# A new order of turns for the first layer of a two-layer recurrent and attention kernel

## The chip, the core and the metric

The kernel runs on one core of one Trainium2 chip. The metric is the device time of one execution in microseconds (us). The times of before are three runs of it; beside them stands one profiled execution, from which all durations below come.

## The reference, cut to what matters

Two layers are computed one after the other, each as `x + s * silu(g)` on normalised tokens.

```python
x = L0_attn_x                                  # (8, 256, 128)
xn = _layernorm(x)
s = _L0_attn_ref(xn, ...)                      # gated slot attention, 8 heads, 64 slots
g = _silu(_L0_ffn_ref(xn, ...))                # 16 experts, 8 chosen, and a shared one
x = x + s * g
xn = _layernorm(x)
s = _L1_attn_ref(xn, ...)                      # four encoder layers, linear attention
g = _silu(_L1_ffn_ref(xn, ...))                # two layers of local attention with an MLP
x = x + s * g
```

The gated slot attention of layer 0 is the recurrence below (`step1`, then a softmax over the slots, then `step2`); the kernel computes it in chunks of 8 tokens.

```python
hk = hk * jnp.exp(g_t)[:, :, None, :] + k_t[..., :, None] * s_t[..., None, :]
ok = jnp.einsum('bhk,bhkm->bhm', q_t, hk)
...
qv = jax.nn.softmax(ok, axis=-1)
...
hv = hv * jnp.exp(g_t)[..., :, None] + s_t[..., :, None] * v_t[..., None, :]
ov = jnp.einsum('bhm,bhmv->bhv', qv_t, hv)
```

## The kernel before

**Streams and turns.** Each engine's program is made of several generators, the streams, each of which issues a step and yields. A string of letters per engine, in the table `TURNS`, says which stream goes next; `turns` (L199) walks it. The order is thus written out by hand, step for step, and each engine works off its instructions in that order. An instruction whose semaphore isn't there yet holds all that stand behind it on its engine. The semaphores themselves are set in the steps and don't depend on the letters.

```python
def turns(order, **streams):
    for name in order:
        next(streams[name])
```

**Streams of layer 0.** The layer goes through 8 batches of 256 tokens, b = 0 to 7.

- `g`, slot attention. On TensorE (PE) for each batch: transposed tokens (`x_t`, L390), projections fg1, qk, kv (L398 to L409), forget gates (L417), `mid` and `decay` products (L429, L435), which need softplus of ScalarE (ACT, L684), near products (L448), spread products (L459), states (L479), their transposes (L492), the slots, and transposes for the read-out (L523, L531). VectorE (DVE) empties their banks: qk_t (L871), slot_w (L885), qk_near (L896), q_spread (L905), scans (L919), softmax (L924 to L933). The spread products reuse banks that qk_near has to empty.
- `r`, read-out of a batch that `g` has finished: on PE near_v (L550), the far products in two halves (L565; each half fills both banks of the stream, so the second waits until DVE has emptied the first), read (L579), the transpose of og (L586) and attn (L593). On DVE near_w (L956), far (L964), far_sum (L968), og_ms (L972 to L979), og (L982), silu (L985) and x1 (L992, L994). Between og_ms and og stands GpSimd's (POOL's) power, og_rms (L817), and ahead of silu a tanh of ACT that needs all sums of the batch.
- `m`, the experts: for e = 0 to 16 PE computes in e (L606, L607) and out e (L615); ACT takes a tanh (L737), DVE the hidden product (L1011, L1013), ACT weighs the output into `part` (L746), and POOL adds it to y (L829 for e = 0, L832 after; below, sum y7 is that of e = 7). ACT may weigh e only when the sum of e - 2 is done.
- `n` on DVE and POOL normalises the tokens of the next pair of batches; `c` on POOL clears a buffer.

PE and DVE take turns of `g` for batch b + 1 and of `r` and `m` for batch b side by side, so that one covers the waits of the others.

**Streams of layer 1 that run inside layer 0.** `p` on DVE and POOL normalises finished tokens for layer 1. `i` on POOL is layer 1's setup: its first step waits for `tables_loaded` and casts ident_b and window_b (L1599, L1600), its second waits for `enc_loaded` and adds one to e_row and bq (L1604, L1605). These loads are issued by SyncE in layer 0, behind the 16 DMAs that bring the values of batch 1 into kv_chunks:

```python
if b == 1:
    early.load_weights(sync, const1, wa, wf)
```

and the waiting step is

```python
pool.wait_ge(tables_loaded, N_TABLES)
pool.tensor_copy(ident_b[:], ident[:]).then_inc(masks, 1)
```

Their first users are in layer 1, behind 500 us.

Of the kernel before, what the change touches and what calls it, by code (L numbers as in the profile page):

```python
# [1054 lines left out]
def layer1(ctx, nc, x1, out, wa, wf, const, psum, early, over):  # L1055
# [626 lines left out]
    def on_vector(dve):  # L1682
# [204 lines left out]
        "ggrgrgrgrgrgrgwsrsrwrwxsxsxsxsxsxsxsxsxsxsxsxsxsxszzzzxxzzzz"),  # L1887
    "tensor": (
        "ggggggggggmmgmgggmmggmmggmmggmmggggggggmmmmgggrgggrmmggrmmmrgggmmgmgrmmgmmgmgmmgmgmmmrggmmmgmgggggggggmmmmgggr"
        "gggrggmmmrmrgggmmgmrmgmmgmmgmgmmgmgmmmmgrgmmgmgmmgggggmgggmmmmmggggggrggmmmmrrgggmmgmrgmmmgmmgmgmmmgrgmmmgmgmm"  # L1890
        "mmgrgmmgggmgmgmmgggmmmmmggggggrggmmmmrgggmmgmrgmmgmmgmgmmmmgrgmmmmggmmgmgmmmgggmgmgmmgggmmmrmmgggrgggrggmmmmrr"
        "gggmmgmrgmmmgmmgmgmmmgrgmmmgmgmmmmgrgmmgggmgmgmmgggmmmmmggggggrggmmmmrgggmmgmrgmmgmmgmgmmmmgrgmmmmggmmgmgmmmgg"
        "gmgmgmmgggmmrmmmgggrgggrggrmmrmrgggmgmmgmmgmmgmgmmgmgmmmmgrgmmmgmgmmmmggggggggmmmmrggsmssssmmssmmsssssrasmmsmm"
        "mrmsmmmmssmmmmssrsmmmmmmmmsmsrmssmmmmsmmmmxxrraasaxxxbxasxbxassssxbssxxbxaxaxssbsssbxxxsbaxxsxxbxssssxxssxxaxa"
        "xaxssabaassbsbbbasbbsaaxssxssxssxxabxbxbbssaasssaxaxxsbxxxsxbssssxssxxbaxxbxaxssxaassabsaasbbbsbaxxssxssxssxbb"
# [128 lines left out]
```

## Time and profile before

| | before |
|---|---|
| median of 3 runs | 1210.05 us (1206.33 to 1212.98) |
| the profiled execution's own time | 1206.74 us |
| its span | 1204.1 us |
| mean granted TensorE clock | 0.968 |
| PE busy | 1059.1 us (88%) |
| PEld (weight loads, beside PE) | 777.0 us (65%) |
| DVE busy | 958.6 us (80%) |
| ACT busy | 692.9 us (58%) |
| POOL busy | 583.8 us (48%) |
| the chain that ended last | PE 49%, DVE 26%, ACT 10%, issue 8%, POOL 3% |

The span runs from the first to the last instruction; the 2.6 us between it and the execution's own time lie around it. Busy times are sums over the whole span, in which layer 0 fills about the first 500 us and layer 1 the rest. An engine that is busy 80% of a stretch may still be what the others wait for at one place in it, so the shares say only where to look. The chain that ended last is followed back from the end, from each instruction to what released it; "issue" is time for which the profile shows no releaser.

### The profile page before, as it was taken

To read this page: it belongs to the slowest core of one execution; us is meant where nothing else is said; L and a number is where in the kernel's file an instruction comes from. 1 tells how busy PE (TensorE), PEld (TensorE's weight loads), DVE (VectorE), ACT (ScalarE), POOL (GpSimd) and SP (SyncE) were. 2 spreads that over 40 slices of the span, in tenths; PEclk is the share of its full clock that TensorE was granted. 3 is DMA by queue.
4 is the path that set the end of the run, shared out by engine and by line. 5 is a ranking of instruction groups with operands and counts; after the bars stand their busy time and mean duration, and the time that the engine had idled before them with its cause. 6 is when DMAs were issued, how large, how long until landed. Compare 5 with 4: busy or idle time off the path is not lost.

```text
span 1204.1 us, 26796 instructions
## 1 busy us (share of the span) xinstructions
PE 1059.1 (88%) x10016; PEld 777.0 (65%) x10032; DVE 958.6 (80%) x2142; ACT 692.9 (58%) x1724; POOL 583.8 (48%) x542
## 2 busy tenths in 40 slices
PE   4987998989999999698899899889988989997987
PEld 3665776767776777466656666466665655764664
DVE  2767778888878887889987977698796888779885
ACT  4362647474747464465666566556766657556453
POOL 3033232333233332747855667367665568275542
PEclk8998999999999999889989999899999999999999
DMA  5021000010001000100500000000000000000001
GB/s 180 2 65 53 12 2 23 2 24 2 15 2 24 2 15 2 36 15 18 176 6 8 13 12 10 3 12 12 10 12 3 13 12 10 3 11 12 19 22 36
DMA packets 25566, 27.25 MB, mean 23 GB/s; under 512 B 8496, under 2 KB 20288, under 8 KB 25440
## 3 DMA queue, kind: packets, MB, share of 16 engines
q1 hardware_dynamic: 25008, 24.77, 7.3%
q8 instruction: 81, 1.33, 0.4%
q10 hardware_dynamic: 432, 0.79, 0.2%
q14 instruction: 45, 0.37, 0.1%
HBM read 16.11 MB, written 2.10 MB: 15 GB/s over the span
## 4 chain that ended last, share of the span: by engine, by line
PE 49%; DVE 26%; ACT 10%; issue 8%; POOL 3%; another core or an unknown queue 1%; DMA 1%; POOLq 0%; SPq 0%; DVEq 0%; ACTq 0%
PE bank L615 4%; PE bank L1342 4%; PE bank L1314 4%; PE bank L606 4%; PE bank L607 3%; PE bank L1306 3%; PE bank L479 3%; ACT sim L1530 3%; PE bank L565 2%; PE bank L1449 2%; DVE l_sq L1787 2%; DVE norm L1783 1%; DVE l_sq L1793 1%; PE bank L459 1%
## 5 line engine op out<-in xcount | busy, mean ns | idle before, releaser
L832 POOL TENSOR_TENSOR y<-y,part 128x256 f32<-128x256 f32 x128 | 97.5, 762 | 231.2 <-ACT part L746 229.2
L746 ACT ACTIVATE part<-bank,mix 128x128 f32<-128x128 f32 x272 | 85.2, 370 | 89.5 <-PE bank L615 80.9
L1640 POOL TENSOR_TENSOR l_turned<-l_qk,l_rot 128x256 f32<-128x256 f32 x128 | 117.0, 945 | 14.1 <-ACT l_qk L1508 14.1
L1648 POOL TENSOR_TENSOR sim<-sim,sim_rec 128x1024 f32<-128x1024 f32 x32 | 60.6, 1897 | 99.6 <-DVE sim_rec L1824 99.6
L1644 POOL TENSOR_TENSOR rnorm<-norm,half_pow 128x16 f32<-128x16 f32 x32 | 105.9, 3308 | 2.6 <-DVE norm L1784 1.2
L1342 PE MATMUL bank<-l_w,l_h 128*128 128x512 f32 x192 | 93.0, 612 | 5.4 <-ACT l_h L1502 4.2
L615 PE MATMUL bank<-w_down_t,hid 128*128 128x128 f32 x544 | 89.8, 290 | 6.4 <-DVE hid L1013 5.5
L615 PEld LDWEIGHTS bank<-w_down_t,hid 128*128 128x128 f32 x544 | 76.7, 195 | 25.5 <-issue 15.7
L737 ACT ACTIVATE tanh_g<-bank 128x256 f32<-128x256 f32 x136 | 53.0, 389 | 65.4 <-PE bank L607 55.3
L1530 ACT ACTIVATE sim<-sim 128x128 f32<-128x128 f32 x256 | 75.2, 296 | 22.0 <-DVE sim L1818 21.9
L606 PE MATMUL bank<-xn_t,w_in_t 128*128 128x256 f32 x272 | 86.8, 401 | 0.2 <-issue 0.2
L607 PE MATMUL bank<-xn_t,w_in_t 128*128 128x256 f32 x272 | 82.2, 384 | 0.0
L1623 POOL TENSOR_TENSOR e_rstd<-e_var,half_pow 128x4 f32<-128x4 f32 x32 | 39.1, 1222 | 78.1 <-DVE e_var L1169 77.9
L1011 DVE SCALAR_TENSOR_TENSOR hid<-tanh_g,bank 128x256 f32<-128x256 f32 x136 | 55.7, 410 | 17.4 <-ACT tanh_g L737 16.4
L1783 DVE TENSOR_REDUCE norm<-l_sq 128x16 f32<-128x1024 f32 x32 | 38.9, 1216 | 36.3 <-ACT l_sq L1512 36.3
L1306 PE MATMUL bank<-e_h,e_w 128*128 128x512 f32 x128 | 63.1, 607 | 2.8 <-ACT e_h L1487 2.4
L1173 DVE TENSOR_SCALAR e_n<-x_enc,e_mom,e_rstd 128x128 f32<-128x128 f32 x128 | 61.7, 542 | 3.9 <-POOL e_rstd L1623 3.8
L1013 DVE TENSOR_TENSOR hid<-hid,bank 128x256 f32<-128x256 f32 x136 | 57.2, 420 | 4.7
L1342 PEld LDWEIGHTS bank<-l_w,l_h 128*128 128x128 f32 x192 | 32.7, 192 | 39.8 <-issue 17.8
L607 PEld LDWEIGHTS bank<-xn_t,w_in_t 128*128 128x128 f32 x272 | 52.8, 194 | 7.5
L1524 ACT ACTIVATE l_q_t<-bank 128x512 f32<-128x512 f32 x32 | 19.1, 595 | 60.2 <-PE bank L1352 60.2
L1441 PE MATMUL bank<-l_s,l_wm 128*128 128x512 f32 (+1 forms) x96 | 48.5, 618 | 5.3 <-ACT l_o L1562 3.9
(262 smaller groups left out, 2943.2 us busy)
## 6 DMA issues: line engine op xcount, KB each, us to landing
l_v<-l_v SPq DMA_DIRECT2D x32, 128.0 KB, 2.3
e_w<-L_attn_w SPq DMA_DIRECT2D x4, 768.0 KB, 7.2
w_in_t<-L_ffn_w_in SPq DMA_DIRECT2D x4, 512.0 KB, 5.9
kv_chunks<-kv SPq DMA_DIRECT2D x128, 16.0 KB
l_wm<-L_ffn_w SPq DMA_DIRECT2D x2, 789.0 KB, 8.3
l_w<-L_ffn_w SPq DMA_DIRECT2D x2, 768.0 KB, 9.5
w_down_t<-L_ffn_w_down SPq DMA_DIRECT2D x4, 256.0 KB, 6.4
e_row<-L_attn_row SPq DMA_DIRECT2D x2, 512.0 KB, 5.6
```

The costliest lines, as they stand in the source:

```text
L606: pe.matmul(M.tile(job)[:, 0:T], w_in_t[:, e, 0, :], h, start=True, stop=True)
L607: M.is_filled(pe.matmul(M.tile(job)[:, T:2 * T], w_in_t[:, e, 1, :], h, start=True, stop=True), job)
L615: last = pe.matmul(M.tile(job)[:, t * D:(t + 1) * D], hid[:, n % 2, t * P:(t + 1) * P], w_down_t[:, e, :], start=True, stop=True)
L746: last = act.activation(part[:, n % 2, t, :], M.tile(job)[:, t * D:(t + 1) * D], ACT.Copy, scale=mix[:, p, t, e:e + 1])
L832: ins = pool.tensor_tensor(y[:, p], y[:, p], part[:, n % 2], ALU.add)
L1173: last = dve.tensor_scalar(dst[:, t, :], x[:, t, :], mom[:, t, 0:1], rstd[:, t:t + 1], ALU.subtract, ALU.mult)
L1306: bank.is_filled(pe.matmul(bank.tile(job)[:], w1[:, k * P:(k + 1) * P], e["h"][:], start=True, stop=True), job)
L1342: Lo.is_filled(pe.matmul(Lo.tile(job)[:], l_h[:, t * P:(t + 1) * P], l_w[lf][:, a * INNER:(a + 1) * INNER], start=True, stop=True), job)
L1530: last = act.activation(sim[:, t, h, :], sim[:, t, h, :], ACT.Exp, accum_out=sim_sum[:, t, h:h + 1])
L1640: last = pool.tensor_tensor(turned[:, t, hs, to], qk[:, t, hs, src], by, ALU.mult)
L1644: pool.tensor_tensor(rnorm[:, t, :], norm2[:, t, :], half_pow[:], ALU.pow).then_inc(SL["rnorm"], 1)
L1648: pool.tensor_tensor(sim[:, t], sim[:, t], sim_rec[:, t].unsqueeze(2).to_broadcast([P, FH, P]), ALU.mult).then_inc(SL["weights"], 1)
```

## The change

Letters of the table are put in another order, those of layer 0 and of the layer 1 steps that run inside it; layer 1's own part of the table stays as it was. No function changes, and no wait. On POOL the two turns `i` move: they stood behind v_keep of batch 1 and behind the sum of expert 8 in batch 0, and stand now behind the last sum of batch 0. The rest moves turns of `r` in batches 1 to 5 against those of `m` and `g` (and `p`). One line of the table, before and after:

```diff
     "gpsimd": (
-        "connggmmmmmmngmgimrmimmmmmmmmmmggmmrmmmmmmmmmmmmmggmnmmmrmmmmmmmmmmmmmggmpmmmmmmmmrmmmmmmmmggmmmmrmmmmmmmmmmmm"
+        "connggmmmmmmngmgmrmmmmmmmmmiimmggmmrmmmmmmmmmmmmmggmnmmmrmmmmmmmmmmmmmggmpmmmrmmmmmmmmmmmmmggmmrmmmmmmmmmmmmmm"
...
```

By batches of PE's turns: batch 1, the second half of far goes ahead of in 4; batch 2, the first half goes ahead of out 1. In batches 3, 4 and 5 the first half goes ahead of out 1 and the second half ahead of the mid products; read goes ahead of the spread products in 3 and 5 and ahead of the mid products in 4; og_t and attn of batch 3 move from the head of batch 4 in between the state products of batch 3. DVE in batches 2 to 5 takes near_w ahead of the hidden product of e = 1; in 3 to 5 both halves of far and far_sum stand ahead of slot_w. POOL takes og_rms behind the sum of e = 3 in batch 3, and of e = 1 in batch 4. ACT's og_t of batch 3 moves along.

**POOL in batch 0**, from its second q_heads on (y is the experts' sum, og_rms the read-out's power; ident_b, window_b, e_row and bq are the setup of layer 1). The difference:

```order
 L832 TENSOR_TENSOR y<-y,part 128x256
 L811 COPY v_keep<-kv 128x256
+L832 TENSOR_TENSOR y<-y,part 128x256
+L817 TENSOR_TENSOR og_rms<-og_ms,half_pow 128x16
+L832 TENSOR_TENSOR y<-y,part 128x256 x9
 L1599 CAST ident_b<-layer_tables 128x128
 L1600 CAST window_b<-layer_tables 128x256
-L832 TENSOR_TENSOR y<-y,part 128x256
-L817 TENSOR_TENSOR og_rms<-og_ms,half_pow 128x16
-L832 TENSOR_TENSOR y<-y,part 128x256
 L1604 TENSOR_SCALAR e_row<-e_row 128x2x128
 L1605 TENSOR_SCALAR bq<-e_col 128x2
```

The sum y7, og_rms and the sum y8 no longer stand behind the cast of ident_b; all four setup instructions stand behind the last sum of batch 0.

**PE in batch 3**, from out 0 to the spread products of batch 4 (L565 is one half of far, L579 read, L429 the mid products, L459 spread). Before:

```order
L615 MATMUL bank<-w_down_t,hid 128x128 x2
L606 MATMUL bank<-xn_t,w_in_t 128x256
L607 MATMUL bank<-xn_t,w_in_t 128x256
L565 MATMUL bank<-v_state,slot_q_t 64x128 x16
L429 MATMUL bank<-softplus,tables 128x512 x2
L435 MATMUL bank<-tables,softplus 128x32 x8
...
L615 MATMUL bank<-w_down_t,hid 128x128 x2
L565 MATMUL bank<-v_state,slot_q_t 64x128 x16
L459 MATMUL bank<-qk_t,tables 64x256 x8
```

Now:

```order
L565 MATMUL bank<-v_state,slot_q_t 64x128 x16
L615 MATMUL bank<-w_down_t,hid 128x128 x2
L606 MATMUL bank<-xn_t,w_in_t 128x256
L607 MATMUL bank<-xn_t,w_in_t 128x256
L565 MATMUL bank<-v_state,slot_q_t 64x128 x16
L429 MATMUL bank<-softplus,tables 128x512 x2
L435 MATMUL bank<-tables,softplus 128x32 x8
...
L615 MATMUL bank<-w_down_t,hid 128x128 x2
L579 MATMUL bank<-v_keep,near_w 64x16 x32
L459 MATMUL bank<-qk_t,tables 64x256 x8
```

The first half of far stands one output and one input of the experts earlier, the second half ahead of the mid products, and read takes the second half's old place.

**DVE in batch 3**, between the hidden product of e = 3 and the first q_spread (L964 far, L968 its sum, L885 slot_w, L896 qk_near, L972 to L979 og_ms). Before:

```order
L1013 TENSOR_TENSOR hid<-hid,bank 128x256
L885 SCALAR_TENSOR_TENSOR to_mid<-tanh_f,to_mid 128x512 x2
L896 TENSOR_TENSOR qk_near<-bank,tables 128x256 x4
L1011 SCALAR_TENSOR_TENSOR hid<-tanh_g,bank 128x256
L1013 TENSOR_TENSOR hid<-hid,bank 128x256
L964 TENSOR_TENSOR far<-bank,tables 128x4x128
L905 TENSOR_TENSOR q_spread<-bank,tables 128x512 x2
```

Now:

```order
L1013 TENSOR_TENSOR hid<-hid,bank 128x256
L964 TENSOR_TENSOR far<-bank,tables 128x4x128 x2
L968 TENSOR_REDUCE far_sum<-far 128x128
L885 SCALAR_TENSOR_TENSOR to_mid<-tanh_f,to_mid 128x512 x2
L896 TENSOR_TENSOR qk_near<-bank,tables 128x256 x4
L1011 SCALAR_TENSOR_TENSOR hid<-tanh_g,bank 128x256
L1013 TENSOR_TENSOR hid<-hid,bank 128x256
L972 TENSOR_TENSOR og<-bank,far_sum 128x256
L975 TENSOR_TENSOR og<-og,den 128x256
```

Two evictions of far and its sum now stand ahead of slot_w and qk_near, and og_ms stands ahead of q_spread.

## Rows read from the trace of the kernel before

**Rows 1.** Windows view, 250 to 300 us: busy us (xcount) by engine, PEclk, DMA share, GB/s.

```profile
250.00:300.00 50.00, 47.24 (x600) 36.38 (x602) 42.55 (x101) 29.83 (x72) 17.78 (x21) 1.00 0.06 15
```

**Rows 2.** The windows view around the stall, finer stretches; same columns.

```profile
85.00:90.00 5.00, 2.09 (x21) 1.13 (x20) 0.00 (x0) 1.92 (x6) 1.61 (x4) 1.00 0.75 248
...
95.00:98.00 3.00, 2.21 (x18) 1.19 (x19) 2.24 (x7) 0.00 (x0) 0.79 (x2) 0.50 0.04 14
```

**Rows 3.** Timeline of PE: start us, length us, instruction [idle before <-releaser].

```profile
86.50 0.59 PE L607 MATMUL bank<-xn_t,w_in_t 128*128 128x256 f32 x2
95.79 1.99 PE L459 MATMUL bank<-qk_t,tables 64*64 64x256 f32 x16 [8.70 <-DVE qk_near L896]
97.71 0.69 PE L586 MATMUL bank<-tables,og 128*128 128x128 f32 x2
98.19 1.06 PE L615 MATMUL bank<-w_down_t,hid 128*128 128x128 f32 x4
...
100.63 1.09 PE L459 MATMUL bank<-qk_t,tables 64*64 64x256 f32 x16
101.65 0.71 PE L615 MATMUL bank<-w_down_t,hid 128*128 128x128 f32 x4
102.20 0.60 PE L606 MATMUL bank<-xn_t,w_in_t 128*128 128x256 f32 x2
...
103.16 0.67 PE L479 MATMUL bank<-kv_chunks,to_mid 64*64 64x128 f32 x16
```

**Rows 4.** Timeline of DVE over the same stretch and at batch 0's end; same columns.

```profile
81.50 0.18 DVE L979 TENSOR_SCALAR og_ms<-og_ms 128x16 f32<-128x16 f32 x1
...
92.64 0.94 DVE L982 TENSOR_TENSOR og<-og,og_rms 128x256 f32<-128x256 f32 x1 [9.64 <-POOL og_rms L817]
93.50 1.48 DVE L885 SCALAR_TENSOR_TENSOR to_mid<-tanh_f,to_mid 128x512 f32<-128x512 f32 x2
94.90 1.40 DVE L896 TENSOR_TENSOR qk_near<-bank,tables 128x256 f32<-128x256 f32 x4
...
115.48 0.42 DVE L985 SCALAR_TENSOR_TENSOR silu_y<-silu_y,y 128x256 f32<-128x256 f32 x1 [0.23 <-ACT silu_y L768]
```

**Rows 5.** Timeline of POOL over the same stretch and behind batch 0; same columns.

```profile
88.39 0.30 POOL L1599 CAST ident_b<-layer_tables 128x128 bf16<-128x128 f32 x1 [12.73 <-DMA lnf_b<-L_attn_lnf_b]
...
88.99 0.72 POOL L832 TENSOR_TENSOR y<-y,part 128x256 f32<-128x256 f32 x1
89.67 2.93 POOL L817 TENSOR_TENSOR og_rms<-og_ms,half_pow 128x16 f32<-128x16 f32 x1
92.57 0.72 POOL L832 TENSOR_TENSOR y<-y,part 128x256 f32<-128x256 f32 x1
93.49 1.42 POOL L1604 TENSOR_SCALAR e_row<-e_row 128x256 f32<-128x256 f32 x1 [0.19 <-DMA e_w<-L_attn_w]
...
128.19 0.40 POOL L829 COPY y<-part 128x256 f32<-128x256 f32 x1 [13.20 <-ACT part L746]
```

**Rows 6.** Timeline of ACT, the expert sum that POOL adds next; same columns.

```profile
79.78 0.61 ACT L746 ACTIVATE part<-bank,mix 128x128 f32<-128x128 f32 x2
```

**Rows 7.** DVE's groups by form, 150 to 300 us: busy us, mean ns | idle before.

```profile
L964 DVE TENSOR_TENSOR far<-bank,tables 128x512 f32<-128x512 f32 x8 | 5.3, 685 | 1.7 <-PE bank L565 1.7
L968 DVE TENSOR_REDUCE far_sum<-far 128x128 f32<-128x1024 f32 x4 | 4.9, 1218 | 0.3
...
L982 DVE TENSOR_TENSOR og<-og,og_rms 128x256 f32<-128x256 f32 x3 | 1.3, 420 | 0.3 <-POOL og_rms L817 0.3
```

**Rows 8.** Timeline of PE in batch 2, the second half of the far products.

```profile
200.90 2.03 PE L565 MATMUL bank<-v_state,slot_q_t 64*64 64x128 f32 x32 [1.48 <-DVE far L964]
```

**Rows 9.** Waits of PE, 131 to 500 us: us in total, times, longest.

```profile
PE bank L565 <- DVE far L964: 3.0, 2, 1.5
PE bank L398 <- ACT xn_t L649: 2.8, 5, 0.7
PE bank L429 <- ACT softplus L684: 2.6, 2, 1.3
```

More of the change, by code:

```diff
@@ L1889 @@
         "ggggggggggmmgmgggmmggmmggmmggmmggggggggmmmmgggrgggrmmggrmmmrgggmmgmgrmmgmmgmgmmgmgmmmrggmmmgmgggggggggmmmmgggr"
-        "gggrggmmmrmrgggmmgmrmgmmgmmgmgmmgmgmmmmgrgmmgmgmmgggggmgggmmmmmggggggrggmmmmrrgggmmgmrgmmmgmmgmgmmmgrgmmmgmgmm"
-        "mmgrgmmgggmgmgmmgggmmmmmggggggrggmmmmrgggmmgmrgmmgmmgmgmmmmgrgmmmmggmmgmgmmmgggmgmgmmgggmmmrmmgggrgggrggmmmmrr"
-        "gggmmgmrgmmmgmmgmgmmmgrgmmmgmgmmmmgrgmmgggmgmgmmgggmmmmmggggggrggmmmmrgggmmgmrgmmgmmgmgmmmmgrgmmmmggmmgmgmmmgg"
+        "gggrggmrmmmrgggmmgmrmgmmgmmgmgmmgmgmmmmgrgmmgmgmmgggggmgggmmmmmggggggrggmmrmmrgggmmgmrgmmmgmmgmgmmmgrgmmmgmgmm"
+        "mmgrgmmgggmgmgmmgggmmmmmggggggrggmmrmmrgggmmgmrgmmmgmmgmgmmmgrgmmmgmgmmmmgrgmmgggmgmgmmgggmmmmmggggggrggmmrmmr"
+        "rgggmmgmgmmgmmgmgmmmmgrgmmmgmgmmmmgrgmmgggmgmgmmgggmmmmmggggggrggmmrmmrgggmmgmrgmmmgmgmgmmmmggmmmmggmmgmgmmmgg"
         "gmgmgmmgggmmrmmmgggrgggrggrmmrmrgggmgmmgmmgmmgmgmmgmgmmmmgrgmmmgmgmmmmggggggggmmmmrggsmssssmmssmmsssssrasmmsmm"
@@ L1902 @@
         "mmmmmmmmmmmmmggggmgmmgggmgmmgggggmgmgggmmmgggmmmmmmmmmmmmrmmmmmmmmmmgggmgmmmgmmgggmgmmgggggmgmgggmmmgggmmmmmmm"
-        "mmmmmmmmmmmmmmmgggmgmmmgmmgggmmrgggmgggmgmgggmmmgggmmmmmmmmmmmmrmmmmmmmmmmgggmgmmmgmmgggmgmmgggggmgmgggmmmgggm"
+        "mmmmmrmmmmmmmmmmgggmgmmmgmmgggmgmmgggggmgmgggmmmgggmmmmmmmmmmmmrmmmmmmmmmmgggmgmmmgmmgggmgmmgggggmgmgggmmmgggm"
         "mmmmmmmmmmmmmmmmmmmmmgggmgmmmgmmgggmrgmggmgggmggggmmmgggmmmmmmmmmmmmmmmrmmmmmmmmgggggmgggmmgmgsmsssssmsssssmmm"
@@ L1916 @@
         "nnnrgggggmmggmggmmggmggmggmggmmgggggmmnrrnggrrmrrrrrmrgggmggmmggmggmmggmggrmrggmmmmmgggggmmrrggrrrrrrrmmgrggmm"
-        "ggmggmggmmggmmggmggmgmggggmrmrmgmgmmrrnnrrrrmmrrgggmrgmggmgmrggmmggmmggmmggmmgmggggmrmrmgmgmmrrpprrrmmgggmrggr"
-        "mggmrmggmmrggmgmgmggmmrmgmggggmrmrmggmmmrrnrrrrmmrrgggmrgmggmgmrggmmggmmggmmggmmgmggggmrmrmgmgmmrrpprrrmmgggmr"
-        "ggrmggmrmggmmrggmgmgmggmmrmgmggggrmrmmggmrrmmrrrrrrrmgggmmggrmggmggmmggmmggmmggmmgggggmomqqassssmrmrmasmmrsmms"
+        "ggmggmggmmggmmggmggmgmggggmrmrmgmgmrrmnnrrrrmmrrgggmrgmggmgmrggmmggmmggmmggmmgmggggmrmrmgmgmrrmprrprmmrrrgggmr"
+        "gmggmgmrggmmggmmggmmggmmgmggggmrmrmgmgmrrmnrrrrrrmmrgggmggmrggmmggmmggmmggmmggmmgmggggmrmrmgmgmrrmprrprmmrrrgg"
+        "gmrgmggmgmggmmggmgmgmggmmrmgmggggrmrmmggmrrmmrrrrrrrmgggmmggrmggmggmmggmmggmmggmmgggggmomqqassssmrmrmasmmrsmms"
         "rspmrmrrmmpsmmsmmsmrrsmmrmrmqmrsrrabaabasspasxpaaqsbssbbxbasxbaxsbbassxxxsbbxbsssxsaaasssbbsabssasxaabbasxaaxs"
```

## The prediction

> **What bounds the kernel now.** I read the windows first. In a settled stretch of the first layer TensorE (PE) is busy 47.24 of 50 us at full granted clock, VectorE (DVE) 42.55, ScalarE (ACT) 29.83 and GpSimd (POOL) 17.78 [rows 1]. The order of turns can therefore win there only what PE stands idle, under 3 us in 50, and DVE, at 85%, is the next to run out. The stretch around 90 us is another matter: PE is busy 2.09 of 5 us from 85, and after it the granted clock is 0.50, which is the lower of its two levels, 1.2 instead of 2.4 GHz [rows 2].
>
> Then I followed that hole back. PE ends its last matmul at 86.50 + 0.59 = 87.09 and starts the next, the first spread product of batch 1, at 95.79, after 8.70 us of waiting for qk_near of DVE [rows 3]. DVE had its og_ms ready at 81.50 + 0.18 = 81.68, and then stood 9.64 us in front of the og of batch 0, waiting for og_rms of POOL. Behind that og in DVE's order stand slot_w (L885) and qk_near (L896), which batch 1 needs [rows 4]. POOL had everything for og_rms at 81.68, but an in-order engine was held by something else: it stood 12.73 us at the cast of ident_b, a setup step of the second layer, for the DMAs of tables that SyncE issues late. Only at 88.39 could it go on: expert sum y7 at 88.99, og_rms at 89.67 for 2.93 us [rows 5]. So a DMA that the first layer doesn't need stops, through POOL and DVE, the engine that bounds it.
>
> **The change, part by part.**
>
> 1. *The two setup steps of POOL move behind the sixteenth sum of batch 0.* Sum y7 waits then for its part alone, which ACT has at 79.78 + 0.61 = 80.39 [rows 6]; it lasts 0.72 and ends near 81.1. og_rms starts at 81.68 + about 0.1 for the handover, lasts 2.93, and ends near 84.7, where it ended at 92.60 before. DVE's og starts 0.04 after it, as before: 84.7 for 92.64, **7.95 us earlier**. slot_w and qk_near follow at the same lengths, and the spread product, 95.79 before, can start at 87.84. PE is free at 87.09, so of the 8.70 about 0.75 stays as a wait.
> 2. *The clock.* From 95.79 to the second spread product at 100.63 PE takes 4.84 us. The same kinds of step at full clock, start to start right behind: a spread product 101.65 - 100.63 = 1.02; an expert's output 102.20 - 101.65 = 0.55; an expert's input 103.16 - 102.20 = 0.96; the og transpose took 98.19 - 97.71 = 0.48 at half clock, so 0.24 to 0.48 [rows 3]. Together 2.77 to 3.01, take 2.9: **1.95 us** more, if the clock stays up. It was 1.00 until PE stood still [rows 2], and the wait that stays is 0.75; later in the same layer PE waits of this size leave rows 1 at 1.00. If it fell all the same the term is 0; it can't be more than 2.1. The second spread product then stands at 90.7, 9.9 us earlier. DVE keeps up: from qk_near (1.40) it owes one hidden product of 0.8, and can take the spread results near 89.2, beside PE's own steps.
> 3. *What the two steps cost in the new place.* They wait for nothing: the tables were there at 88.39 and the encoder's weights at 93.49 [rows 5], while the new place lies just ahead of the silu of batch 0, at 115.48 - 9.9 = 105.6 [rows 4]. POOL was idle there for 13.20 us up to its next sum, at 128.19 [rows 5], so what is queued behind the steps isn't late. But their longest piece, 1.42 us on e_row, now lies beside DVE's silu and x1 of batch 0, with scans for PE behind them. The nearest row of such a neighbourhood: DVE's og at 92.64 took 0.94 beside POOL's sum at 92.57, against 0.42 on the mean elsewhere [rows 4, 5, 7], 0.52 more. Bounds: 0 (the two never meet) and 1.9 (0.5 for one meeting and 1.42 for a whole e_row). I take **-0.5**, the one meeting that a row shows. The Trainium skill ("SBUF — State Buffer", section "SBUF: two separate sides") has a rule that speaks against this move: a DVE operation with two inputs in SBUF and a GpSimd one that reads SBUF lock each other out for the whole instruction. The trace agrees: the sum ends at 93.29, 0.65 us after og began, and 0.65 + 0.42 = 1.07 is near the 0.94 of an og that sat it out. By that rule the price here would be one full e_row, 1.4 to 1.9 instead of 0.5; it is a rival below.
> 4. *Batches 2 to 5: the far products of the read-out.* PE stands 1.48 us before the second half in batch 2, for DVE to empty the banks of the first [rows 8]; there are two such waits, 3.0 in all, and two of 1.3 for ACT's softplus, 2.6 in all [rows 9]. The change puts the first half one expert's output and input earlier (0.55 + 0.96), and in batches 3 and 5 puts the second half, 2.03 us of work, in front of the softplus wait. DVE takes near_w before a hidden product so that banks are free, and its tokens' normalisation behind far. In batches 3 and 5 the 1.3 is covered, but the second half has now itself to wait for two evictions of 0.69 [rows 7], part of it open: +0.9 each. In batches 2 and 4 the 1.48 shrinks by what DVE is ahead, about a third: +0.5 each. Sum +2.8.
> 5. *What these batches give back.* In batch 4 the read product comes ahead of the mid products and needs a bank that DVE empties after its first eviction, 0.69, more than the wait saved leaves open: -0.2. The attn product of batch 3 no longer fills the wait for xn_t at the head of batch 4; there were five of these, 0.7 at most, and the filled one was shorter by 0.4 [rows 9]: -0.4. Sum of parts 4 and 5: **+2.2**. Upper bound: all of 3.0 + 2.6 goes, 5.6. Lower bound: each of the four batches turns one eviction into a new wait, 4 x 0.69 = -2.8.
> 6. *The rest.* Batch 1's far product moves one step within PE work that nothing waits for; og_rms, og and the og_t and attn steps of batches 3 and 4 move earlier by turns. Cover: ACT is idle 40% there. If that cover were gone, one step of og_t, 0.4, would show. I take 0. The second layer's turns are untouched, and start when the first is done.
>
> Sum: 7.95 + 1.95 - 0.5 + 2.2 = **11.6 us**. The span of 1204.1 becomes 1192.5, and the profiled execution's 1206.74 becomes 1195.1. Its own time lies 3.3 under the median of the three runs, 1210.05; against that median the forecast is 1198.4, say **1198**. About 0.5%, 6 us, is what a measurement of this kernel can tell from no change, and the three runs lie 6.7 apart.
>
> **Rivals.**
>
> - *The lock decides* (part 3 by its upper bound): silu or x1 of batch 0 waits for all of e_row. For it: the og of 0.94. Against it: DVE needs ACT's tanh first, so the pieces may miss each other. With 1.9 in place of 0.5 the gain is 10.2, so 1199.8. Chance 0.12. (This is the case of the rule of the Trainium skill, page "SBUF — State Buffer", section "SBUF: two separate sides".)
> - *The batches give nothing*: DVE, at 85%, now has far, its sum and og_ms ahead of slot_w and turns PE's old waits into new ones, at the lower bound. 7.95 + 1.95 - 0.5 - 2.8 = 6.6, so 1203.4. For it: DVE is the next to run out [rows 1]. Against it: batch 2 already runs in nearly this order, with 1.48 as its longest wait. Chance 0.09.
> - *The stall stays under another name*, and the change does not do what it says: og_rms is late for another reason, or the freed clock falls all the same and DVE's chain of og, slot_w, qk_near sets the pace. Then at most half of part 1 comes: 4 us, 1206. Against it: og_ms and the part are there at 81.68 and 80.39, both some 8 us ahead of their use. Chance 0.05.
> - *Slower than before*: in batches 2 to 5 all that now stands ahead of slot_w on DVE lies open on PE. Two evictions of 0.69 and a sum of 1.22 are 2.6, and the og_ms group that batch 4 adds about 2; taken as 4.6 in each of four batches that is 18.4. Less the 9.4 of parts 1 to 3 it is 9 us slower, 1219. It decides from 9.4 / 4 = 2.4 us a batch on. Against it: PE has expert products between, which do not need slot_w. Chance 0.03.
> - *The forecast itself*: 0.71.
>
> **How the numbers follow.** The likeliest case gives 1198. Its own bounds are 0 to 1.95 for the clock, the 1.9 of part 3, and -2.8 to 5.6 for the batches, which won't all fall on one side. Short falls of the granted clock come elsewhere too, one more or one fewer is worth some 2 us, as part 2 shows. Down to 1191 takes in the batches' upper bound and a fall fewer; up to 1204 takes in the lock and batches that give nothing. Outside lie the stall that stays, the slower case, and the edge of the runs' own scatter. Faster by over 0.5%: the forecast, the lock and most of the batches' case, 0.71 + 0.12 + 0.07 = 0.90. Within 0.5%: 0.07. Slower: 0.03.
>
> **What would show it.** In the profile after, POOL's longest idle for a DMA is gone and og_rms of batch 0 stands near 81.8, not 89.67. The wait of PE for qk_near falls from 8.70 to under 1 us, and the granted clock stays 1.00 between 85 and 100 us. The first expert step of each later batch comes some 10 us earlier, rising to about 12 by batch 6; waits of PE for softplus fall under 1 us in all. Wrong would be: a wait above 3 us for DVE before 100 us; a shift at batch 6 under 8, or one that grows and is lost again in the second layer; DVE's silu of batch 0 lasting over 1 us (then the lock's case).

## The result and the profile after

| | before | after |
|---|---|---|
| median | 1208.81 us (11 runs, 1200.84 to 1213.84) | 1196.14 us (11 runs, 1190.55 to 1208.17) |
| ratio | 1 | 0.9908 (95%: 0.9882 to 0.9933) |
| the profiled execution's own time | 1206.74 us | 1190.96 us |
| its span | 1204.1 us | 1188.9 us |

The change is 0.9% faster; forecast were 1198 us and 1191 to 1204. Over eleven runs the median of before is 1208.81, in place of the 1210.05 of the three that were known.

The head of the page of after, and of its chain of waits:

```profile
span 1188.9 us, 26796 instructions
...
PE 1055.1 (89%) x10016; PEld 772.5 (65%) x10032; DVE 958.0 (81%) x2142; ACT 692.8 (58%) x1724; POOL 583.9 (49%) x542
...
PE 51%; DVE 26%; ACT 9%; issue 7%; POOL 3%; another core or an unknown queue 1%; DMA 1%; POOLq 0%; SPq 0%; DVEq 0%; ACTq 0%
```

The same instructions are busy for about as long (PE 1055.1 us for 1059.1, DVE 958.0 for 958.6). What went is idle time. The windows around the former stall (busy us of PE, PEld, DVE, ACT, POOL, then granted clock, DMA share, GB/s):

```profile
85.00:90.00 5.00, 5.00 (x50) 3.28 (x42) 4.73 (x11) 1.99 (x6) 0.73 (x1) 1.00 0.95 357
...
95.00:98.00 3.00, 3.00 (x33) 2.44 (x32) 2.52 (x5) 1.45 (x5) 0.70 (x2) 1.00 0.01 3
```

Where PE was busy 2.09 of 5 us it is busy all 5, and the clock that was 0.50 between 95 and 98 us is 1.00, against [rows 2]. The DMAs of the second layer's tables are still there (share 0.95, for 0.75 before); they only stop nobody. PE's timeline, against [rows 3]:

```profile
83.06 0.59 PE L607 MATMUL bank<-xn_t,w_in_t 128*128 128x256 f32 x2
84.70 1.09 PE L459 MATMUL bank<-qk_t,tables 64*64 64x256 f32 x16 [1.05 <-DVE qk_near L896]
...
87.63 1.09 PE L459 MATMUL bank<-qk_t,tables 64*64 64x256 f32 x16
...
106.14 2.17 PE L492 MATMUL bank<-tables,k_state 128*128 128x128 f32 x16 [2.03 <-DVE k_state L919]
```

PE still waits for qk_near, 1.05 us for 8.70, and needs 87.63 - 84.70 = 2.93 us up to the second spread product, in place of 4.84. DVE's, against [rows 4]:

```profile
81.74 0.95 DVE L982 TENSOR_TENSOR og<-og,og_rms 128x256 f32<-128x256 f32 x1 [2.18 <-POOL og_rms L817]
82.61 1.28 DVE L885 SCALAR_TENSOR_TENSOR to_mid<-tanh_f,to_mid 128x512 f32<-128x512 f32 x2
83.82 1.40 DVE L896 TENSOR_TENSOR qk_near<-bank,tables 128x256 f32<-128x256 f32 x4
...
102.48 0.42 DVE L985 SCALAR_TENSOR_TENSOR silu_y<-silu_y,y 128x256 f32<-128x256 f32 x1 [0.23 <-ACT silu_y L768]
102.82 0.37 DVE L1016 TENSOR_SCALAR score<-score 128x32 f32<-128x32 f32 x1
...
104.67 1.22 DVE L919 TENSOR_TENSOR_SCAN k_state<-bank,chunk_decay 128x512 f32<-128x512 f32 x1
```

And POOL's, against [rows 5]:

```profile
78.78 2.93 POOL L817 TENSOR_TENSOR og_rms<-og_ms,half_pow 128x16 f32<-128x16 f32 x1 [1.02 <-DVE og_ms L979]
81.68 0.73 POOL L832 TENSOR_TENSOR y<-y,part 128x256 f32<-128x256 f32 x1
...
101.94 0.29 POOL L1599 CAST ident_b<-layer_tables 128x128 bf16<-128x128 f32 x1
...
102.56 1.07 POOL L1604 TENSOR_SCALAR e_row<-e_row 128x256 f32<-128x256 f32 x1
```

og_rms starts at 78.78, as soon as og_ms is there, and DVE's og follows it at once. The setup steps stand behind the sum of expert 16, at 101.94, and wait for nothing. The og took 0.95 us again, beside the same sum of POOL.

The profiled spans differ by 15.2 us. To compare stages I take PE's own marks: the transpose of batch 1's tokens (L390) and the routing product (L622) of each batch, start to start. The first mark lay at 64.53 us before and at 61.09 after; 3.44 us of the 15.2 are thus won ahead of anything that was moved. In the other executions it lay anywhere between 60.49 and 66.02 us, and I count it as no part of the change.

| stretch, us | before | after | setup turns only | setup turns put back | behind sum 8 |
|---|---|---|---|---|---|
| batch 1's transpose to batch 1's routing | 48.84* | 39.28 | 39.28 | 49.63* | 40.20 |
| batch 1 | 70.94 | 71.15 | 71.16 | 70.94 | 70.93 |
| batch 2 | 62.23* | 60.14 | 60.64 | 60.15 | 62.20* |
| batch 3 | 59.57 | 59.33 | 60.14 | 59.33 | 60.15 |
| batch 4 | 60.50 | 60.95 | 61.94* | 64.18* | 60.48 |
| batch 5 | 60.46 | 59.31 | 60.45 | 59.32 | 60.37 |
| batch 6 | 68.00* | 68.18* | 68.25* | 68.23* | 67.00 |

A batch runs from its routing to the next one's. A star marks a stretch in which the granted clock fell to 0.50 for a while. The last three columns are experiments of the next section. Of after's gain 9.56 us lie in the first stretch, where PE stood still; batches 2 to 5 gave 3.03 us, but 1.6 of it is the clock's fall of before in batch 2 (62.23 for 60.64). From batch 6's end on, in the second layer, after took 709.5 us and before 709.0, so the gain isn't lost again there.

Batch 3 of before, 59.57, is shorter than in every other kernel with the same order there (60.14 or 60.15). The rows show why. With the setup turns alone moved, DVE's og_ms of batch 3 and a sum of POOL start together, and og_ms lasts as long as the sum; PE then waits for the scan behind it:

```profile
276.48 0.73 POOL L832 TENSOR_TENSOR y<-y,part 128x256 f32<-128x256 f32 x1 [3.67 <-ACT part L746]
276.49 0.75 DVE L979 TENSOR_SCALAR og_ms<-og_ms 128x16 f32<-128x16 f32 x1
278.51 0.67 PE L479 MATMUL bank<-kv_chunks,to_mid 64*64 64x128 f32 x16 [0.59 <-DVE k_state L919]
```

In before the same two steps start together again, og_ms lasts 0.17 us, and PE doesn't wait at that place:

```profile
285.92 0.76 POOL L832 TENSOR_TENSOR y<-y,part 128x256 f32<-128x256 f32 x1 [3.68 <-ACT part L746]
285.93 0.17 DVE L979 TENSOR_SCALAR og_ms<-og_ms 128x16 f32<-128x16 f32 x1
```

So the meeting cost 0.58 us on DVE and 0.57 us of the batch in those kernels, and before was spared it in this one execution. The rows don't tell why it came out the other way there. In batch 5 before has it too: og_ms took 0.75 us at 405.99, and PE then waited 0.87 us for the scan. In after neither og_ms lies beside a sum (at 259.51 and 379.78, 0.17 us each).

### The profile page after: what moved, and what is told of

It is laid out like the page before. It is cut to its first block, busy times and chain, and to the rows that moved or that the text cites. A ratio compares the mean times of both kernels' runs of the same rounds, so it can differ in the third digit from the quotient of the medians.

```text
span 1188.9 us, 26796 instructions
## 1 busy us (share of the span) xinstructions
PE 1055.1 (89%) x10016; PEld 772.5 (65%) x10032; DVE 958.0 (81%) x2142; ACT 692.8 (58%) x1724; POOL 583.9 (49%) x542
## 4 chain that ended last, share of the span: by engine, by line
PE 51%; DVE 26%; ACT 9%; issue 7%; POOL 3%; another core or an unknown queue 1%; DMA 1%; POOLq 0%; SPq 0%; DVEq 0%; ACTq 0%
PE bank L615 4%; PE bank L1342 4%; PE bank L1314 4%; PE bank L606 4%; PE bank L607 3%; PE bank L479 3%; PE bank L1306 3%; ACT sim L1530 2%; PE bank L565 2%; PE bank L1449 2%; DVE l_sq L1787 2%; DVE sim_max L1812 2%; DVE norm L1783 2%; DVE l_sq L1793 2%; PE bank L1441 1%
## 5 line engine op out<-in xcount | busy, mean ns | idle before, releaser
L1648 POOL TENSOR_TENSOR sim<-sim,sim_rec 128x1024 f32<-128x1024 f32 x32 | 60.6, 1897 | 99.6 <-DVE sim_rec L1824 99.6
L1352 PE MATMUL bank<-layer_tables,l_qk 128*128 128x128 f32 x256 | 37.1, 290 | 19.2 <-DVE l_qk L1795 19.2
```

## The experiments

Every kernel computes the whole of the reference. Marks and columns are those of above.

**The setup turns alone.** On the kernel before:

```diff
     "gpsimd": (
-        "connggmmmmmmngmgimrmimmmmmmmmmmggmmrmmmmmmmmmmmmmggmnmmmrmmmmmmmmmmmmmggmpmmmmmmmmrmmmmmmmmggmmmmrmmmmmmmmmmmm"
+        "connggmmmmmmngmgmrmmmmmmmmmiimmggmmrmmmmmmmmmmmmmggmnmmmrmmmmmmmmmmmmmggmpmmmmmmmmrmmmmmmmmggmmmmrmmmmmmmmmmmm"
```

> The kernel before with one part of the change: the two setup turns of GpSimd stand behind the last expert sum of batch 0, all else as before. My theory (tables' DMA holds GpSimd, it holds VectorE's og, that holds TensorE): the wait of TensorE for qk_near falls from 8.70 to about 1 us and the granted clock stays 1.00 around 90 us, together 9.5 us, so 0.992 of before. From the first spread product of batch 1 on every batch is as long as before. Rival (the gain of the whole change comes from the reordered far, read and og steps in batches 2 to 5, and the setup wait was hidden by them or comes back later): under 3 us, 0.998 or more.

Measured: 1198.83 us, 0.9912 of before (0.9881 to 0.9943). PE in the place of the stall:

```profile
89.64 1.09 PE L459 MATMUL bank<-qk_t,tables 64*64 64x256 f32 x16 [1.05 <-DVE qk_near L896]
...
92.56 1.09 PE L459 MATMUL bank<-qk_t,tables 64*64 64x256 f32 x16
```

The wait is 1.05, the second spread product follows 2.92 us later, and the first stretch is 39.28 us as in the whole change. The theory stands: this one move is nearly all of the gain (0.9912 for 0.9908 of the whole change). The rival, that batches 2 to 5 carry it, allowed under 3 us.

**The setup turns put back** into the changed kernel:

```diff
     "gpsimd": (
-        "connggmmmmmmngmgmrmmmmmmmmmiimmggmmrmmmmmmmmmmmmmggmnmmmrmmmmmmmmmmmmmggmpmmmrmmmmmmmmmmmmmggmmrmmmmmmmmmmmmmm"
+        "connggmmmmmmngmgimrmimmmmmmmmmmggmmrmmmmmmmmmmmmmggmnmmmrmmmmmmmmmmmmmggmpmmmrmmmmmmmmmmmmmggmmrmmmmmmmmmmmmmm"
```

> The changed kernel with the two setup turns of GpSimd put back to their old places; the orders of batches 1 to 5 stay changed. My theory: the wait of TensorE before 96 us is back with 8 to 9 us and the low clock after it, and the whole is only 1 to 3 us faster than before, 0.998. In the stages: batches 2 to 5 together 1 to 3 us shorter than before, as in the changed kernel. Rival (the batches carry the gain): 8 us or more faster, 0.993 or less.

Measured: 1208.93 us, 0.9999 of before (0.9973 to 1.0026). PE:

```profile
92.08 1.99 PE L459 MATMUL bank<-qk_t,tables 64*64 64x256 f32 x16 [8.96 <-DVE qk_near L896]
...
97.17 1.37 PE L459 MATMUL bank<-qk_t,tables 64*64 64x256 f32 x16
```

The wait is back with 8.96 us, the step behind it takes 1.99 again, and the two spread products are 5.09 us apart. The rival is excluded. What batches 2 to 5 bring can't be told from no change in the times: 0.998 lies inside the interval. It shows in the lengths of the single batches alone. Their sum over batches 2 to 5, 242.98 us for 242.76 of before, is not the 1 to 3 us less that I expected: a fall of the clock in batch 4 ate it in this execution (64.18 for 60.95):

```profile
315.00:319.00 4.00, 3.06 (x42) 2.08 (x41) 2.92 (x5) 3.96 (x6) 0.00 (x0) 1.00 0.13 25
319.00:323.00 4.00, 4.00 (x66) 3.44 (x65) 3.76 (x8) 0.43 (x2) 0.72 (x1) 0.58 0.12 23
323.00:327.00 4.00, 4.00 (x14) 2.45 (x13) 2.14 (x6) 2.17 (x4) 2.67 (x1) 0.56 0.03 6
```

PE is busy all the time between 319 and 327 us, at a clock of 0.58 and 0.56. The wait close ahead of it is the bank wait before read that the changed order has there:

```profile
318.87 2.97 PE L579 MATMUL bank<-v_keep,near_w 64*64 64x16 f32 x64 [0.94 <-DVE far L964]
```

**The tables' DMA early, the turns old.** On the kernel before, in SyncE's part of slot attention:

```diff
-                if b == 1:
+                if b == 0:
                     early.load_weights(sync, const1, wa, wf)
```

> The kernel before, all turns as before, but SyncE issues the second layer's tables and weights behind the value DMAs of batch 0 instead of batch 1, so that they have landed long before the setup turns. My theory says that the lateness of the DMA is the cause, not the place of the turns: the same gain as moving the turns, 8 to 10 us (0.992), and GpSimd's 12.7 us of idle at ident_b is gone while its order is the old one. Against it: 3.4 MB of loads now lie beside batch 0's own start, and if they delay its value DMAs up to 5 us come back. Rival (the place of the turns matters, by what they do beside VectorE, not by their wait): no gain, 1.00.

Measured: 1198.97 us, 0.9916 of before (0.9883 to 0.9949). POOL, in the old order:

```profile
72.53 0.40 POOL L811 COPY v_keep<-kv 128x256 f32<-128x256 f32 x1
72.88 0.29 POOL L1599 CAST ident_b<-layer_tables 128x128 bf16<-128x128 f32 x1
...
79.51 2.93 POOL L817 TENSOR_TENSOR og_rms<-og_ms,half_pow 128x16 f32<-128x16 f32 x1 [1.02 <-DVE og_ms L979]
...
83.11 1.04 POOL L1604 TENSOR_SCALAR e_row<-e_row 128x256 f32<-128x256 f32 x1
```

ident_b follows v_keep with no wait, og_rms comes when og_ms does, and the first stretch is 39.51 us. So it was the DMA's lateness that cost, and an order of turns with the wait in an innocent place is one cure, an earlier DMA another. Batch 0 did not suffer from the loads: the first mark lay at 61.82 us.

This kernel also prices the setup steps' new place, since it has them elsewhere. DVE from the silu of batch 0 to the scan:

```profile
103.43 0.43 DVE L985 SCALAR_TENSOR_TENSOR silu_y<-silu_y,y 128x256 f32<-128x256 f32 x1 [0.23 <-ACT silu_y L768]
103.78 0.17 DVE L1016 TENSOR_SCALAR score<-score 128x32 f32<-128x32 f32 x1
...
105.40 1.22 DVE L919 TENSOR_TENSOR_SCAN k_state<-bank,chunk_decay 128x512 f32<-128x512 f32 x1
```

That is 105.40 - 103.43 = 1.97 us, against 104.67 - 102.48 = 2.19 in after, where e_row lies beside it. The score step took 0.17 here and 0.37 there. With the steps in any other place batch 1 took 70.93 or 70.94 us, and with them behind the last sum 71.15 to 71.17, as long as DVE's order there was that of after: a price of 0.22 us.

**The setup turns behind the sum of expert 8**, so that og_rms is free and the sums from expert 9 on are not:

```diff
     "gpsimd": (
-        "connggmmmmmmngmgimrmimmmmmmmmmmggmmrmmmmmmmmmmmmmggmnmmmrmmmmmmmmmmmmmggmpmmmmmmmmrmmmmmmmmggmmmmrmmmmmmmmmmmm"
+        "connggmmmmmmngmgmrmiimmmmmmmmmmggmmrmmmmmmmmmmmmmggmnmmmrmmmmmmmmmmmmmggmpmmmmmmmmrmmmmmmmmggmmmmrmmmmmmmmmmmm"
```

> The kernel before, with the two setup turns behind the sum of expert 8 in batch 0: og_rms is free of them, the sums from expert 9 on are not. If only og_rms mattered, all of the 9.5 us comes. If an engine in order holds whatever stands behind, as my theory has it: the sum of expert 9 can't run before the encoder's weights are there (93.5 us), ScalarE's weighing of expert 11 waits for it, its bank isn't free, and TensorE stands some 3 to 5 us at an expert's input; 5 us of the 9.5 are gained, the rest is lost again at about 92 to 96 us.

Measured: 1198.14 us, a single run, so the time itself says little and the stretches are read. POOL, and ACT's weighing of expert 11:

```profile
85.60 0.29 POOL L1599 CAST ident_b<-layer_tables 128x128 bf16<-128x128 f32 x1 [2.81 <-DMA lnf_b<-L_attn_lnf_b]
...
89.98 0.87 POOL L1604 TENSOR_SCALAR e_row<-e_row 128x256 f32<-128x256 f32 x1 [3.74 <-DMA e_w<-L_attn_w]
...
91.01 1.59 POOL L832 TENSOR_TENSOR y<-y,part 128x256 f32<-128x256 f32 x2
```

```profile
91.83 0.63 ACT L746 ACTIVATE part<-bank,mix 128x128 f32<-128x128 f32 x2 [3.33 <-POOL y L832]
```

The sum of expert 9 runs at 91.01, and ACT's weighing stood 3.33 us, as expected; PE lost only 40.20 - 39.28 = 0.9 us. The expectation of 3 to 5 missed. PE began the input of expert 14 at 92.51, just as ACT had emptied its bank (91.83 + 0.63 = 92.46), and its matmuls before that ended at 92.45. I had not counted the work that stands between a part and its bank's next use.

**The setup turns behind og_rms**, one sum earlier, to test that reading:

```diff
     "gpsimd": (
-        "connggmmmmmmngmgimrmimmmmmmmmmmggmmrmmmmmmmmmmmmmggmnmmmrmmmmmmmmmmmmmggmpmmmmmmmmrmmmmmmmmggmmmmrmmmmmmmmmmmm"
+        "connggmmmmmmngmgmriimmmmmmmmmmmggmmrmmmmmmmmmmmmmggmnmmmrmmmmmmmmmmmmmggmpmmmmmmmmrmmmmmmmmggmmmmrmmmmmmmmmmmm"
```

> The kernel before, with the two setup turns right behind og_rms of batch 0, ahead of the sum of expert 8. Behind that sum (the run before this one of the same kind) the sum of expert 9 came 7.1 us late and TensorE lost only about 1 us, since a part may wait two experts before its bank is missed; I had expected 3 to 5. By that reading, the sum of expert 8 comes at 91 us instead of 81.7, ScalarE's weighing of expert 10 waits for it from 86.9 to 91.7, and its bank is missed at the expert input due at 89.2: TensorE stands about 3 us and the stretch from batch 1's token transpose to batch 1's routing is 42.5 us, against 39.3 in the changed kernel and 48.8 in the one before. Rival (the sums don't reach TensorE at all, the 1 us was something else): 39.3 to 40.2.

Measured: 1197.82 us, a single run again, the first stretch 103.91 - 60.49 = 43.42 us. POOL, ACT and PE:

```profile
84.09 0.29 POOL L1599 CAST ident_b<-layer_tables 128x128 bf16<-128x128 f32 x1 [2.99 <-DMA lnf_b<-L_attn_lnf_b]
...
88.71 0.87 POOL L1604 TENSOR_SCALAR e_row<-e_row 128x256 f32<-128x256 f32 x1 [3.98 <-DMA e_w<-L_attn_w]
...
89.74 2.46 POOL L832 TENSOR_TENSOR y<-y,part 128x256 f32<-128x256 f32 x3
```

```profile
90.56 0.62 ACT L746 ACTIVATE part<-bank,mix 128x128 f32<-128x128 f32 x2 [5.10 <-POOL y L832]
```

```profile
91.23 1.22 PE L606 MATMUL bank<-xn_t,w_in_t 128*128 128x256 f32 x2 [3.00 <-ACT part L746]
92.25 1.06 PE L607 MATMUL bank<-xn_t,w_in_t 128*128 128x256 f32 x2
```

PE stands 3.00 us at the input of expert 13, for ACT's part, as expected. The rest of the 4.1 us over 39.28 fits the clock, 0.50 around 92 to 94 us: that input takes 1.22 + 1.06, and did 0.60 + 0.59 on the same place of after. So the buffers between POOL and PE swallow nearly all of the lateness when the sums come 7 us late from expert 9 on (0.9 us lost), and pass on 3.0 us of it, with a fall of the clock behind, when the lateness begins at expert 8. Each of the two is one execution.

**Batch 4 ordered as batch 3.** On the changed kernel, three lines of `TURNS`, those of PE, POOL and DVE. On PE read goes from right behind the second half of far to behind out 3; on POOL og_rms goes from behind the sum of e = 1 to behind that of e = 3; on DVE the second eviction pair of far and far_sum go two hidden products later, og_ms goes from ahead of slot_w to behind qk_near and a hidden product, and og goes later with it:

```diff
-        "rgggmmgmgmmgmmgmgmmmmgrgmmmgmgmmmmgrgmmgggmgmgmmgggmmmmmggggggrggmmrmmrgggmmgmrgmmmgmgmgmmmmggmmmmggmmgmgmmmgg"
+        "gggmmgmrgmmgmmgmgmmmmgrgmmmgmgmmmmgrgmmgggmgmgmmgggmmmmmggggggrggmmrmmrgggmmgmrgmmmgmgmgmmmmggmmmmggmmgmgmmmgg"
...
-        "connggmmmmmmngmgmrmmmmmmmmmiimmggmmrmmmmmmmmmmmmmggmnmmmrmmmmmmmmmmmmmggmpmmmrmmmmmmmmmmmmmggmmrmmmmmmmmmmmmmm"
+        "connggmmmmmmngmgmrmmmmmmmmmiimmggmmrmmmmmmmmmmmmmggmnmmmrmmmmmmmmmmmmmggmpmmmrmmmmmmmmmmmmmggmmmmrmmmmmmmmmmmm"
...
-        "gmggmgmrggmmggmmggmmggmmgmggggmrmrmgmgmrrmnrrrrrrmmrgggmggmrggmmggmmggmmggmmggmmgmggggmrmrmgmgmrrmprrprmmrrrgg"
+        "gmggmgmrggmmggmmggmmggmmgmggggmrmrmgmgmrrmnrrrmmrrrgggmrgmggmgmrggmmggmmggmmggmmgmggggmrmrmgmgmrrmprrprmmrrrgg"
```

> The changed kernel with batch 4 ordered as its batch 3 is: read behind the expert's third output instead of ahead of the mid products, VectorE's second far pair, far_sum, og_ms and og where batch 3 has them, og_rms behind the sum of expert 3. My theory: the 0.95 us wait of TensorE for a bank before read and the 0.38 before the spread product are gone, batch 4 takes 60.0 us instead of 60.95, the next batches stay as they are: 1 us in the whole, too little for the times alone (0.999), to be read from the batch's length. Rival (the loss of batch 4 comes from its empty head, from which og_t and attn were taken, 0.74 against 0.30 us of wait for xn_t): 60.6 us or more.

The waits in batch 4 of after that it is about:

```profile
309.26 2.04 PE L579 MATMUL bank<-v_keep,near_w 64*64 64x16 f32 x64 [0.95 <-DVE far L964]
...
318.36 1.09 PE L459 MATMUL bank<-qk_t,tables 64*64 64x256 f32 x16 [0.38 <-DVE qk_near L896]
```

Measured: 1193.98 us, 0.9887 of before (0.9854 to 0.992). PE goes from the second half of far to the mid products without a wait:

```profile
306.69 2.04 PE L565 MATMUL bank<-v_state,slot_q_t 64*64 64x128 f32 x32
308.66 1.98 PE L429 MATMUL bank<-softplus,tables 128*128 128x512 f32 x4
```

Batch 4 took 59.77 us in place of 60.95, 1.18 less for the 1 expected; the rival wanted 60.6 or more. The other batches are the same within 0.02 up to batch 5. The times can't tell this kernel from after.

**DVE's last scans of batch 1 first**, ahead of silu and x1 of batch 0 and of the score step of batch 1 (L1016), on the changed kernel. In DVE's string "rmrgg" becomes "ggrmr":

```diff
-        "nnnrgggggmmggmggmmggmggmggmggmmgggggmmnrrnggrrmrrrrrmrgggmggmmggmggmmggmggrmrggmmmmmgggggmmrrggrrrrrrrmmgrggmm"
+        "nnnrgggggmmggmggmmggmggmggmggmmgggggmmnrrnggrrmrrrrrmrgggmggmmggmggmmggmggggrmrmmmmmgggggmmrrggrrrrrrrmmgrggmm"
```

> The changed kernel with VectorE's last two scans of batch 1 ahead of the silu, score and x1 steps of batch 0 and 1. My theory: TensorE waits 2.03 us for the k_state scan behind these steps, and that wait shrinks to under 0.3, while the score and mix come 2.4 us later, which ScalarE's tanh of expert 1 and then VectorE's hidden products feel; they lie ahead of the slots' softmax on VectorE, so half of it comes back: 1 us in batch 1. Rival (the chain silu, score, mix is what batch 1 needs): batch 1 is as long as before or longer, 71.1 us or more.

Measured: 1195.79 us, 0.9904 of before (0.9877 to 0.9932). PE's wait for the scan, and ACT's for the mix (the experts' weights):

```profile
110.07 2.17 PE L492 MATMUL bank<-tables,k_state 128*128 128x128 f32 x16 [1.58 <-DVE k_state L919]
```

```profile
114.76 0.38 ACT L737 ACTIVATE tanh_g<-bank 128x256 f32<-128x256 f32 x1 [1.87 <-DVE mix L1035]
```

The wait fell from 2.03 to 1.58 and not under 0.3, because the scan now waits for PE's own state product; and ACT's tanh waits 1.87 us for a mix that comes late. From batch 1's routing to the first transposes of its queries PE took 17.23 us (16.64 in after), and the batch 72.79, with a fall of the clock in it that begins behind those transposes. So 0.59 us are lost ahead of the fall, where 1 us of gain was expected. The rival stands: batch 1 needs silu, score and mix no later than the scans.

**DVE's moments behind far in batch 2**, on the kernel with batch 4 like batch 3. The turn `n` that computes the variances of the next tokens goes two turns later, behind both halves of far:

```diff
-        "ggmggmggmmggmmggmggmgmggggmrmrmgmgmrrmnnrrrrmmrrgggmrgmggmgmrggmmggmmggmmggmmgmggggmrmrmgmgmrrmprrprmmrrrgggmr"
+        "ggmggmggmmggmmggmggmgmggggmrmrmgmgmrrmnrrnrrmmrrgggmrgmggmgmrggmmggmmggmmggmmgmggggmrmrmgmgmrrmprrprmmrrrgggmr"
```

> The kernel with batch 4 ordered like batch 3, and in batch 2 VectorE's moments of the last tokens behind the two evictions of far instead of ahead of them. My theory: TensorE's 0.78 us wait for these evictions before the second half of far is gone, since they now start 1.5 us earlier than VectorE could; batch 2 takes 59.4 instead of 60.15 us, the rest is as it was: 0.7 us, too little for the times, which should be 0.988 of before. Rival (the moments' 1.5 us, now later, push far_sum and the hidden products, and the wait comes back at the mid products or the spread product): 60.0 or more.

In batch 2 of after PE had waited

```profile
187.61 2.04 PE L565 MATMUL bank<-v_state,slot_q_t 64*64 64x128 f32 x32 [0.78 <-DVE far L964]
```

and now goes on without:

```profile
191.61 2.04 PE L565 MATMUL bank<-v_state,slot_q_t 64*64 64x128 f32 x32
```

Batch 2 took 59.32 us for 60.15 of the kernel that it is built on, as expected. Measured: 1188.80 us, 0.9861 of before (0.9841 to 0.9881), the best of the kernels here. Against after's 0.9908 (0.9882 to 0.9933) the intervals just part. The batches account for 1.18 + 0.83 = 2.0 us of that, 0.17%. The rest I take for the clock: its five runs had a mean of 0.978 against 0.973 of after's eleven, which at the 8.5 us for 0.01 of the last section is 3.9 of the 6.7 us between the two means, and leaves 2.8. The experiment can't show more than the 2.0 of the batches.

## Why the prediction was right

*Part 1, the stall.* Forecast: og and the spread product 7.95 us earlier, a wait of 0.75 left. Measured from the first mark: the spread product at 95.79 - 64.53 = 31.26 before and 84.70 - 61.09 = 23.61 after, 7.65 us, with 1.05 left. Moving the DMA (same gain) and moving the turns back (no gain) show the chain DMA, POOL, DVE, PE from both ends.

*Part 2, the clock.* Forecast 1.95, measured 4.84 - 2.93 = 1.91.

*Part 3, the new place.* Forecast -0.5, measured -0.22. From the rule of the Trainium skill ("SBUF — State Buffer", section "SBUF: two separate sides"), by which a DVE operation with two inputs in SBUF and a GpSimd one that reads SBUF lock each other out for a whole instruction, the estimate was 1.4 to 1.9. Here e_row lay from 102.56 to 103.63 and was 1.07 us for 1.42. silu, begun 0.08 ahead of it, and x1, begun behind its end at 103.86, kept their 0.42, so neither had to sit it out. The score step, with one input, lay inside and grew by 0.20, but ended at 103.19, ahead of e_row's end; POOL's spans are rough, so this alone doesn't decide whether it was locked out for a part of e_row or slowed. Elsewhere a step of the same kind did last as long as the neighbour: og_ms, 0.75 beside a sum of 0.73, in the rows above. silu and x1 missed e_row, which was the argument against the rival; the rule itself isn't refuted by it. The one meeting that I took from the og of before did not happen, and a smaller one did.

*Parts 4 and 5, the batches.* Forecast +2.2. From stretches without a fall of the clock: batch 2, 60.64 to 60.14, +0.5 as forecast. Batch 5, 60.36 to 59.31, +1.05 for 0.9 (from before's own 60.46 it is 1.15). Batches 3 and 4 must be taken together, since the og_t and attn products of batch 3 moved from the head of 4 into 3: 60.14 + 60.48 = 120.62 to 59.33 + 60.95 = 120.28, +0.34, where 0.9 + 0.5 - 0.2 - 0.4 = 0.8 was forecast. The 60.14 is the length that the other kernels with the old order have; against this trace's 59.57 + 60.50 the two batches lose 0.21. Sum +1.9. The term that was too high is that of batch 4: the bank wait before read was 0.95, where I had allowed the 0.5 gained and 0.2 lost. Giving batch 4 the order of batch 3 brought 1.18 us. That edit moved read, far, og_ms and og_rms together, so it prices that order and not the place of read alone; both waits that it was to remove, 0.95 and 0.38, are part of it.

That the sum came near is partly luck. The forecast had batches 3 and 5 gain by covering the wait for softplus, 1.3 each, less a new wait at the second half of far. The wait for softplus went as forecast, and no such new wait came. But of the gains counted here 0.57 in batch 3 is the meeting of og_ms with POOL's sum that the new order avoids, and about as much in batch 5 (the same 0.58 us on DVE, and PE's 0.87 us wait for the scan gone; by itself this wasn't tested). The forecast doesn't name it. Without it parts 4 and 5 would have brought about 0.8 us for 2.2.

PE's waits from 119 to 490 us in after, against [rows 9], were:

```profile
PE bank L398 <- ACT xn_t L649: 3.3, 5, 0.7
...
PE bank L579 <- DVE far L964: 1.3, 2, 0.9
...
PE bank L565 <- DVE far L964: 0.8, 1, 0.8
```

The waits for softplus are gone, and so is one of 0.9 us for the scan. Of the 3.0 us before the far products 0.8 is left, and the wait before read has grown from 0.3 to 1.3. The waits for xn_t at the heads of the batches add up to 3.3 for 2.8, so the attn product that had filled one of them was worth about the 0.4 of part 5.

*The sum* was 11.6 us; the parts as measured give 7.65 + 1.91 - 0.22 + 1.9 = 11.2. The medians differ by 12.7, 1208.81 to 1196.14; the 1.5 us more lie inside the interval and have no stage of their own. Forecast was 1198 from a median of three runs that lay 1.2 above that of eleven.

*The rivals.* The lock case and the case of batches that give nothing are excluded by the figures above, the stall under another name by the 1.05 us wait and the clock of 1.00. For the slower case all of DVE's work ahead of slot_w should have lain open on PE; the only new wait for it was the 0.38 us before the spread product of batch 4.

## What to carry to other kernels

Look for the DMA behind an in-order engine before counting its busy time: POOL was 48% busy and ended 3% of the chain, but one cast of a table that nothing needed for 400 us stood at the head of its queue, and cost 9.5 us two engines away. Either move the waiting step to where its engine idles anyway, or issue the load earlier: both gave the same. And count, for each late step, how many buffers lie between it and the engine that bounds: with the sums 7 us late from expert 9 on 0.9 us was lost, with the sum of expert 8 late too 4.1. Last, compare a batch with the same batch of several kernels before counting its change as a gain: a step of 0.17 us that met another engine's in some executions was worth 0.57.

## What the runs showed of the clock

I had taken short falls of the granted clock for noise of some 2 us. The mean granted clock of an execution goes with most of its scatter. The eleven runs of after:

```
mean granted clock   us
0.961                1208.17
0.963                1205.55
0.965                1202.94
0.972                1196.36
0.974                1196.35
0.976                1190.96
0.978                1190.55, 1191.64, 1196.14
0.979                1191.41
0.981                1192.25
```

A line through them loses 8.5 us for each 0.01 of mean clock and leaves 1.8 us of scatter, where the times alone have 6.0. The same kind of line through other kernels' runs gives between 3.9 and 9.3 us for 0.01. Read at a clock of 0.970, each by its own line, before stands at 1207.5 (46 runs), after at 1199.3, the setup turns alone at 1200.3, the turns put back at 1206.0: the same order as the stages give, with some 2 us of uncertainty. That the short falls are what lowers the mean is read from the profiled executions alone.

Nor does it take a stall like the one removed. PE had waited 1.48 us in batch 2 of before, 3.00 us in the first stretch with the setup turns behind og_rms, and 0.94 us in batch 4 with the turns put back, and each time the clock was 0.50 soon after. It held at 1.00 after the same wait of 1.48 us in batch 4 of before and in batch 2 with the setup turns alone, and after 0.95 us in after itself. A fall in a batch cost 1.45 us (61.94 for 60.48), 1.6 us (62.23 for 60.64) or 3.2 us (64.18 for 60.95). Batch 6 had one in every kernel of the table but the one with 67.00 us, and took 1.0 to 1.25 us longer with it. What decides whether a short wait is followed by one stays open here. For a change of one or two us this means that the lengths of stages without a fall can be compared, and the times of a few whole runs can't.
